# Gate and up weights issued by ScalarE's queue, and spare PSUM banks for three steps of a gated feed-forward

**Profiler page.** The page is one execution under the profiler, slowest core; times in us unless marked ns, Lnnn a source line. Parts: engine busy times, 40 slices in busy tenths (PEclk is TensorE's granted clock), DMA queues, the critical chain, the costliest instruction groups (busy, mean ns, idle before and its releaser), DMA issues.

```text
span 146.0 us, 4564 instructions; the slowest of 8 cores (143.9 to 146.0 us)
## 1 busy us (share of the span) xinstructions
PE 127.8 (88%) x1947; PEld 81.1 (56%) x1947; DVE 106.5 (73%) x251; ACT 69.0 (47%) x123; POOL 58.6 (40%) x58
## 2 busy tenths in 40 slices
PE   6947799979979999789998979898979969999970
PEld 2334353646634487564766867695456527565660
DVE  7962698969887389996738977999986886344350
ACT  4065437633538992337479613651318314543510
POOL 8710365335657650236830690200128553063600
PEclk9999999999999999999999999999999999999998
DMA  4699880000000000000000000000000000004004
GB/s 141 157 291 250 184 257 16 4 0 0 0 0 4 2 0 0 0 4 4 7 4 4 4 0 4 4 4 4 0 4 0 4 2 0 4 0 146 0 7 150
DMA packets 5048, 6.11 MB, mean 42 GB/s; under 512 B 416, under 2 KB 4256, under 8 KB 5024
## 3 DMA queue, kind: packets, MB, share of 16 engines
q1 hardware_dynamic: 5024, 5.77, 14.2%
HBM read 4.72 MB, written 1.05 MB: 40 GB/s over the span
## 4 chain that ended last, share of the span: by engine, by line
PE 54%; DVE 14%; issue 11%; POOL 7%; DMA 4%; ACT 4%; SPq 1%; POOLq 0%; DVEq 0%; ACTq 0%
PE ps L1143 29%; PE ps L1223 10%; DMA wu<-w_up 4%; PE ps L1167 4%; PE ps L1298 3%; PE ps L1353 3%; PE ps L1335 3%; DVE stats L726 3%; POOL hT L374 2%; POOL oT L389 2%; DVE scores L841 2%; DVE xr L787 2%; POOL hT L381 2%; DVE h L771 1%; ACT silu L477 1%
## 5 line engine op out<-in xcount | busy, mean ns | idle before, releaser
L381 POOL TENSOR_TENSOR hT<-h,hT 128x512 f16<-128x512 f32 x22 | 26.2, 1193 | 43.3 <-ACT hT L485 43.3
L1143 PE MATMUL ps<-xT,wg 128*128 128x512 f16 (+1 forms) x100 | 24.8, 371 | 2.7 <-ACT xT L470 1.2
L771 DVE SCALAR_TENSOR_TENSOR h<-ps,silu 128x512 f32<-128x512 f32 x24 | 16.5, 688 | 14.1 <-PE ps L1143 5.8
L1143 PE MATMUL ps<-xT,wu 128*128 128x512 f16 (+1 forms) x100 | 24.9, 371 | 1.7 <-DVE h L771 1.6
L477 ACT ACTIVATE silu<-ps 128x512 f32<-128x512 f32 x24 | 14.3, 594 | 24.4 <-PE ps L1143 24.4
L1223 PE MATMUL ps<-wd,hT 128*128 128x256 f16 x192 | 23.6, 273 | 0.0
L1223 PEld LDWEIGHTS ps<-wd,hT 128*128 128x128 f16 x192 | 18.8, 98 | 5.3
L485 ACT ACTIVATE hT<-h 128x512 f16<-128x512 f32 x24 | 14.9, 625 | 14.2 <-DVE h L771 14.1
L1143 PEld LDWEIGHTS ps<-xT,wu 128*128 128x128 f16 x100 | 9.1, 98 | 12.4 <-DVE h L771 3.5
L1143 PEld LDWEIGHTS ps<-xT,wg 128*128 128x128 f16 x100 | 9.3, 98 | 11.7 <-ACT xT L470 1.5
L356 POOL TENSOR_TENSOR rstd<-var_eps,minus_half 128x4 f32<-128x4 f32 (+1 forms) x7 | 6.6, 938 | 15.4 <-DVE var_eps L741 15.4
(11 more groups left out here) (114 smaller groups left out, 194.0 us busy)
## 6 DMA issues: line engine op xcount, KB each, us to landing
xin<-x SPq DMA_DIRECT2D x4, 256.0 KB, 7.6
out<-xr SPq DMA_DIRECT2D x4, 256.0 KB, 2.5
wd<-w_down SPq DMA_DIRECT2D x1, 768.0 KB, 13.5
wqkv<-w_qkv SPq DMA_DIRECT2D x1, 768.0 KB, 10.2
wg<-w_gate SPq DMA_DIRECT2D x1, 512.0 KB, 8.7
wu<-w_up SPq DMA_DIRECT2D x1, 512.0 KB, 10.6
wg<-w_gate SPq DMA_DIRECT2D x1, 256.0 KB, 6.3
wu<-w_up SPq DMA_DIRECT2D x1, 256.0 KB, 6.5
```

Source lines behind the costliest of these rows:

```text
L381: nc.gpsimd.tensor_tensor(hT16[:, s // KF, s % KF, 1, :], h32[:, n % 2, :], hT16[:, s // KF, s % KF, 0, :], ALU.subtract).then_inc(h_lo_do ...
L771: nc.vector.scalar_tensor_tensor(out=h32[:, n % 2, :] if split else hT[:, s // KF, s % KF, :], in0=ps[:, UP, :], scalar=W_SCALE * (H_UP if ...
L1143: last = nc.tensor.matmul(dst, stationary, moving, start=(i == 0), stop=(i == len(terms) - 1))
```

**Old kernel.**

| what | before |
| --- | --- |
| time, median of 3 runs (lowest to highest) | 148.85 us (147.81 to 149.05) |
| the profiled execution's own time | 148.04 us |
| its span, slowest core (all cores 143.9 to 146.0) | 146.0 us |
| granted TensorE clock, all cores | 0.992 to 0.999 of full speed |
| busy: TensorE, VectorE, ScalarE, GpSimd | 127.8, 106.5, 69.0, 58.6 us |
| loads issued by SyncE, second piece of gate and of up, from issue to landing | 8.7 and 10.6 us |
| down weights, from issue to landing | 13.5 us |

**Reference program.**

```python
def ffn(x, w_gate, w_up, w_down):            # weights are int32, scaled by 1/127
    gate = einsum('bsd,hd->bsh', x, wg)
    up = einsum('bsd,hd->bsh', x, wu)
    return einsum('bsh,dh->bsd', silu(gate) * up, wd)

def attn(x):
    q, k, v = split(x @ qkv_w + qkv_b, 3)    # by heads
    q, k = elu(q) + 1, elu(k) + 1
    context = einsum('bhld,bhlde->bhle', q, cumsum(einsum('bhld,bhle->bhlde', k, v), 2))
    norm = einsum('bhld,bhld->bhl', q, cumsum(k, 2))
    return (context / (norm[..., None] + 1e-6)).reshape(b, l, e) @ out_w + out_b

x = x + 0.5 * ffn(layernorm(x))
x = x + attn(layernorm(x))
x = x + 0.5 * ffn(layernorm(x))
```

**Patch.** ScalarE, not SyncE, now issues the four gate and up loads, ahead of everything else in its program. SyncE's queue keeps the other loads in their order. In steps 1, 3 and 5 the gate product goes to bank 6 and the up product to bank 7; all other steps keep banks 0 and 1. Each product waits for the last step that used its own pair of banks. The order of the pieces on each engine stays.

```diff
+SPARE_BANK = (1, 3, 5)
...
+        def gate_bank(n):
+            return NUM if n in SPARE_BANK else GATE
+        def up_bank(n):
+            return NUM + 1 if n in SPARE_BANK else UP
+        def last_user(n):
+            return n - 1 if (n in SPARE_BANK) == (n - 1 in SPARE_BANK) else n - 2
...
         @block.sync
...
             load_x(0)
-            load_gate_up(0)
-            load_gate_up(1)
             sp.dma_start(wd[:, :, :].bitcast(I32),
...
         @block.scalar
...
+            def load_gate_up(i):
+                cols = PARTS[i]
+                for j, (dst, src) in enumerate(((wg, w_gate), (wu, w_up))):
+                    act.dma_start(dst[:, :, cols].bitcast(I32),
+                                 src[:, cols].rearrange("(k p) n -> p k n", p=P)).then_inc(gate_up_loaded[j][i], 16)
+            load_gate_up(0)
+            load_gate_up(1)
...
-                nc.scalar.activation(silu[:, n % 2, :], ps[:, GATE, :], ACT.Silu,
+                nc.scalar.activation(silu[:, n % 2, :], ps[:, gate_bank(n), :], ACT.Silu,
...
-                                               in0=ps[:, UP, :], scalar=W_SCALE * (H_UP if split else 1.0) / XN_UP,
+                                               in0=ps[:, up_bank(n), :], scalar=W_SCALE * (H_UP if split else 1.0) / XN_UP,
...
                 if j == 0:
-                    if b * N_GU + n > 0:
-                        pe.wait_ge(silu_done, b * N_GU + n)
+                    if b * N_GU + last_user(n) >= 0:
+                        pe.wait_ge(silu_done, b * N_GU + last_user(n) + 1)
                 else:
-                    pe.wait_ge(h_done, b * N_GU + (n + 2))
-                last = product(ps[:, (GATE, UP)[j], tok], terms)
+                    pe.wait_ge(h_done, b * N_GU + (last_user(n) + 3))
+                last = product(ps[:, (gate_bank, up_bank)[j](n), tok], terms)
```

More of the change, by code:

```diff
@@ L294, in _ @@
         def _(sp):
[L295 to L299, removed]
             def load_x(h):
```

**Outcome.** The kernel now needs 1.1% more time.

The change made the kernel slower: 150.07 us (median of 20 runs, 149.02 to 151.34) against 148.35 us for the kernel before (20 runs, 147.29 to 149.79), a ratio of 1.0113 with a 95% interval of 1.0089 to 1.0137. The predicted range ended at 149.2 us. Some executions of these kernels are set apart as slow, most clearly where the cores of one die run at a lower clock, and the ratios leave them out.

A forecast was written before the change was run, and what follows sets the result against it. The prediction took VectorE's elementwise chain in the first feed-forward, fed by the weight loads, as the bound. 148.85 - 1.4 (spare banks) - 0.3 (up load) + 0.2 (x) gave about 147.3 us, range 145.6 to 149.2.

The forecast's parts named there:

- The up load gains 0.3 us from a second queue: Start of the first feed-forward: a second queue fills the DMA engines' low early rates, so the up load gains 0.3 us.
- x loses 0.2 us: Start of the kernel: weights now compete with x, ScalarE's slack absorbs some of this, and 0.2 us is lost.
- The spare banks save 1.4 us at h of step 2: First feed-forward: h of step 1 follows step 0 at once; h of step 2 starts near 16.95, not 18.36 us.
- The sum of VectorE's four operations: First feed-forward: cast 0.69, h 0.68, h 0.69 and cast of down 0.96 us add up to 3.0 us before h of step 2.
- The down load arrives by 15.9 us: First feed-forward: down weights, now third on their queue instead of seventh, should land by 15.9 us, a condition of the 1.4 us.
- The strongest way to the other side: Loads at the start: queues share evenly, x lands 1 us and up 2 us later, 150.4 us; slower by over 1% had 0.16.

**Why the prediction was wrong.**

The prediction was 147.3 us, 1.5 us faster than the 148.85 us known then; the kernel became 1.7 us slower (150.07 against 148.35 us, ratio 1.0113, interval 1.0089 to 1.0137).

**The main cause.** With gate and up on ScalarE's queue, the down weights and the loads behind them, which had stood behind gate and up in one queue, are served at the same time, and the second up piece lands 3.0 us later: VectorE begins its cast at 15.61 instead of 12.64 us (median of the cores), and on seven of the eight cores h of the first step follows that cast directly, so everything behind it moves (the first attention projection by 2.0 us). Two runs show it from both sides. With the down load and all behind it held until the up piece had landed, the piece landed at a median of 11.5 us on the very same ScalarE queue. With only the second gate and up pieces on ScalarE's queue, x on time and the clock at full speed up to 14 us, the piece came at 18.26 us and the kernel took 154.91 us. Which of the loads on SyncE's queue took the share was not told apart.

**The second cause, right behind it.** The first half of x shares the engines too. Its statistics begin 1.4 and 1.7 us later and the first gate product 1.2 us later. TensorE idles longer between warm-up and transposes, and on four of the eight cores the clock granted between 10 and 14 us is 0.61 to 0.72 of full speed. In the changed kernel this mostly hides behind the late up load: a core at 0.70 and one at 1.00 made h of the first step at 17.02 and 17.03 us. Take the up load's delay away and it shows. With down and all behind it held until the up piece had landed, h of the first step still came at 15.41 us (13.25 us before), and the kernel took 149.59 us (1.0128). Some of that is the hold: three cores, the two slowest among them, then waited for the down weights. The five that did not were still 1.1 us late at the first attention projection. With the first half of x alone on ScalarE's queue, where nothing waits for the up piece but x is later still, the kernel took 151.30 us (1.0237). So each of the two delays costs time by itself, and no run gives the size of the second as it is in the changed kernel. How much of it is the clock and how much x itself is not settled by the times. At the front, on the five cores that a longer warm-up of TensorE (26 instead of 17 products) kept at full clock with the loads held, h of the first step came at 14.24 us, against 15.41 us over all cores without it.

**Step by step.**

- *The up load gains 0.3 us from a second queue.* This step failed, in its sign: it lost 3.0 us. The low rates at the start were read as room that a second queue would fill for the weights. The queue did fill it (1121 against 1023 GB/s summed over the first five slices, 10% more), but with loads that nothing was waiting for yet. One queue had been an order of priority.
- *x loses 0.2 us.* Wrong by a factor of six at the first gate product (1.2 us), and the lower clock was not thought of.
- *The spare banks save 1.4 us at h of step 2.* The order came out as forecast, the size didn't: from the cast to h of step 2 the changed kernel takes 3.9 us at the median against 4.45 us, 0.55 us less. And it came out by luck: TensorE had both products of step 1 done before h of step 0 because the up piece was late. With the banks alone and the up piece on time, VectorE still waited for TensorE ahead of h of step 1 (0.91 us on one core), and the median from the cast to h of step 2 stayed at 4.45 us. The sum of VectorE's four operations left out that h of step 2 reuses the buffer of step 0, which GpSimd's subtraction frees: 1.14 us of waiting for it on the slowest core. Further gain may come later: with the queue changed and the banks left as they were, the first attention projection came 0.9 us behind the changed kernel's. That kernel took 150.75 us (1.0184), 0.7% more than the changed one, though the intervals of the two overlap.
- *The down load arrives by 15.9 us.* Held: issued at 1.75 us, it took 13.6 us on the slowest core, and on all cores its cast follows without a wait for it.
- *The strongest way to the other side*, x 1 us and up 2 us later for 150.4 us, is the mechanism that happened, with 1.4 to 1.7 us and 3.0 us. That its time came so near is partly luck, as both delays were larger. It was told as the exception, though the page of before had the DMA engines at nine tenths busy and more from 7.3 to 14.6 us, while the up piece was loaded, so that anything let past it had to come out of its share.

The Trainium skill bears on this in "DMA: Bandwidth & Descriptors", section "Queues, rings and completion order": SyncE and ScalarE each own one row of rings on the same 16 DMA engines, and an engine takes turns between the rows that have work. The runs agree: the up piece came at 11.5 us with SyncE's queue empty behind x, at 15.6 us with it busy. Another section of that page of the Trainium skill, "Issuing engines are not separate DMA queues", says that issuing from several engines saves only the time to issue. Here that would have been about 1 us (the up piece was issued at 2.32 instead of 3.27 us), and the sharing took back more than that.

**What to carry to other kernels.**

One DMA queue worked here as a priority list: the up piece that ends the first long wait came at 12.6 us in one queue and at 15.6 us in two. Before splitting a queue, ask what the second one lets past the load that ends the first wait. Moving what is needed last, and not what is needed first, would be the other way to split; no run here tried it. When two arrivals are late together, removing one delay alone can show no gain, so test each of them alone before calling either harmless, and see whether the means of removing one delays something else.

**What the runs showed of the hardware.**

- The 512 KB up piece took 10.6 us from issue to landing in one queue behind x and the other weights, 14.1 us with a second queue busy, and 15.5 us on the slowest core when it was issued at about 6 us beside a busy one.
- After 17 warm-up products at a granted clock of 1.00, TensorE idled 2.31 to 4.14 us ahead of the transposes on four cores of the changed kernel, and the clock granted between 10 and 14 us was 0.61 to 0.72: four products took 1.06 us where they had 0.60 us, the lower clock level. The other four idled 1.57 to 2.44 us and kept 1.00, so the idle time alone does not tell the two apart. Even with x on time it fell on two of eight cores of the kernel with the banks alone (0.60 and 0.61, after 1.40 and 1.54 us idle).
- VectorE's cast of the down weights took 0.95 or 0.96 us on four cores of the kernel before, and 1.44 to 1.62 us on the four where it began in the first half of a GpSimd subtraction. There it ended 0.8 us after the subtraction did, wherever it had begun (15.29 + 1.62 us and 15.46 + 1.44 us, with the subtraction's end at 16.10 and 16.09 us). Where the cast began first, in the changed kernel's slowest core, it kept its 0.95 us.
- A small addition of VectorE lasted until the GpSimd subtraction beside it had ended, in both kernels: 1.14 us from 20.40 us before (the subtraction ran from 20.36 to 21.52 us), 0.57 us from 22.35 us in the changed kernel (21.75 to 22.91 us).
